# First attention's score matmuls over 64 rows, and both maximum matmuls of a step ahead of its weighing

## The chip, the cores and the metric

The kernel runs on all 8 cores of one Trainium2 chip, one batch element on each, with no traffic between cores. A time is that of the slowest core, in microseconds (us). TensorE (PE) multiplies, VectorE (DVE) reduces and combines, ScalarE (ACT) takes exponentials and copies, GpSimd (POOL) does elementwise work, and SyncE (SP) issues transfers.

## What is computed

Two layers of gated cross attention and a mixture of experts, for each core on x of 256 x 128 and a context of 1601 x 128. The change lies in the first layer's attention:

```python
qh, kh, vh = split_heads(layernorm(x) @ Wq + bq), split_heads(ctx @ Wk + bk), split_heads(ctx @ Wv + bv)  # 16 heads of 8
attn = softmax(einsum('bhnc,bhmc->bhnm', qh, kh) / sqrt(8), axis=-1)
out = einsum('bhnm,bhmc->bhnc', attn, vh)
x = x + tanh(g_xattn[0]) * (out.reshape(b, n, 128) @ Wo + bo)
```

Then come the first experts (two of 8 per row, with a router), a second cross attention with one head of 128 and an additive bias, and the second experts.

## The kernel before

First attention goes through 8 units: 2 tiles of 128 queries times 4 groups of 4 heads. A unit's keys and queries are stacked on partitions: each head takes 32 of the 128 rows (high and low fp16 halves of 8 channels in four parts), and `qst[:, g, h, :]` holds head h's queries in its own 32 rows and zeros in the others. So one matmul over 128 rows gives one head's scores, and one with four heads side by side as its moving operand gives all four.

For each unit the scores are computed twice. First with queries on partitions (`s1`, L667: one head, 512 of the keys; `s1_rest`, L672: the last 65 keys of all four heads), only for their maximum: VectorE reduces each bank (L913, L917). `split_max` (L927) gathers the maxima, `put_max` transposes them on TensorE (L676), and ScalarE writes them into a spare row of the queries (L522), so that the second computation subtracts them. Then with keys on partitions (`s2`, L685): 13 tiles of 128 keys in 7 pairs, all four heads in 512 columns, a tile to a bank of 512. ScalarE takes the exponential of a pair (L539) into `probs`, and `weigh` (L699) multiplies it with the values, a head at a time, into 9 columns of the array.

`attention0` writes the order by hand. A step is one pair of one unit: its `s2`, then of the next unit's maxima as many as `PACE` says (2, 2, 2, 2, 3, 1, 2), half of them ahead of the `weigh` of the pair before and half behind it. `put_max` of the next unit follows the last `s2` of a unit. `keep_out` (L534) and `turn_out` (L705) take a unit's result out. Every engine runs its part of this one list in its order.

Results pass through rings: three single banks `pA` (maxima, transposes and, later, the experts' second products), two double banks `pB` (`s2`, `put_max`) and one bank `pO` (the weighing). A matmul waits until the bank's user of three (or two) before is done.

SyncE stacks the keys and queries of the four groups by transfers (L376); the first `s1` of a group waits for them (`q_staged`, `k_staged`). GpSimd meanwhile splits the experts' weights into fp16 halves (L453, L455, L457: 12 pieces), in the same list. The first query tile's next norm is in it as well: `norm` at the start of unit 5, its root on GpSimd (L444), `finish` on VectorE (L873 to L878) in step 5 of unit 6, its transpose (L647) in step 6 and the router's first product (L727) in unit 7.

Of the kernel before, what the change touches and what calls it, by code (L numbers as in the profile page):

```python
# [8 lines left out]
HEADS, HD = 16, 8  # L9
EXPERTS, HID = 8, 512  # L10
PART = 128
# [3 lines left out]
BANK = 512  # L15
CHUNKS = [(c, min(BANK, CTX - c)) for c in range(0, CTX, BANK)]
KEY_PIECES = ((0, BANK), (BANK, 2 * BANK), (2 * BANK, CTX))
GH = 4
GROUPS = HEADS // GH
ROWS = PART // GH  # L20
PARTS = ROWS // HD
UNITS = QT * GROUPS
VALUES = ((0, 8), (8, KT - 1), (KT - 1, KT))
WEIGHS = ((0, 6), (6, 10), (10, KT))
PAIRS = -(-KT // 2)
# [49 lines left out]

def maxima(i):

    chunks = [("s1", i, h, c) for c in range(len(CHUNKS) - 1) for h in range(GH)]
    return chunks + [("s1_rest", i), ("split_max", i)]


# [7 lines left out]
def attention0(splits):  # L89

    steps, queue = [], [step for i in range(1, UNITS) for step in maxima(i)][sum(PACE[-2:]):]
    for n in range(UNITS * PAIRS):
        i, p = divmod(n, PAIRS)
        steps.append(("s2", i, p))
        if p == PAIRS - 1 and i < UNITS - 1:
            steps.append(("put_max", i + 1))
        if p == 2 and i:
            steps.append(("turn_out", i - 1))
        if i == GROUPS and p in (3, 4):
            steps.append((("turn_attn", 0), ("project", 0))[p - 3])  # L100
        steps += FIRST_TILE.get((i, p), [])
        if i == UNITS - 2 and p < QT:
            steps.append(("scale_side", p))
        steps += splits[n * len(splits) // (PAIRS * (UNITS - 1)):(n + 1) * len(splits) // (PAIRS * (UNITS - 1))]
        others, queue = queue[:PACE[p]], queue[PACE[p]:]
        steps += others[:len(others) // 2]
        if n:
            steps.append(("weigh",) + divmod(n - 1, PAIRS))
        if p == 0 and i:
            steps.append(("keep_out", i - 1))  # L110
        steps += others[len(others) // 2:]
    return steps


# [115 lines left out]
def flamingo(nc, io, out):  # L230
    fp32, fp16, u32 = mybir.dt.float32, mybir.dt.float16, mybir.dt.uint32
    ALU, ACT, AX = mybir.AluOpType, mybir.ActivationFunctionType, mybir.AxisListType
    ctx = ExitStack()
    with ctx:
# [38 lines left out]
        kst = sb("kst", [PART, GROUPS, KT * PART], fp16)  # L273
        qst = sb("qst", [PART, GROUPS, GH, SEQ], fp16)
# [5 lines left out]
        probs = [sb(f"probs{r}", [PART, 2 * BANK]) for r in range(3)]  # L280
# [61 lines left out]
        a_full, a_done = sem("a_full"), sem("a_done")  # L342
        b_full, b_done = sem("b_full"), sem("b_done")
# [24 lines left out]
        def unit_rows(i):  # L368

            r, g = divmod(i, GROUPS)  # L370
            return slice(r * PART, (r + 1) * PART), g

        def stack(eng, dst, sources, signal):

            for p, src in enumerate(sources, 1):
                eng.dma_start(dst[p:PART:PARTS], src).then_inc(signal, 16)  # L376

# [102 lines left out]
        def _(act):  # L480
# [3 lines left out]
            for step in PLAN.steps:  # L484
                kind, *a = step
                if ring_of(step) == "B":
                    act.wait_ge(b_full, PLAN.unit(step))
                    banks = pB[(PLAN.unit(step) - 1) % 2]
                elif ring_of(step) == "C" and (kind != "up" or a[-1] == HC - 1):
                    act.wait_ge(c_full, PLAN.unit(step))  # L490
                    bank = pC[(PLAN.unit(step) - 1) % 4]
                if kind == "keys0":
                    c, = a
                    c0, w = CHUNKS[c]
# [5 lines left out]
                elif kind == "keys1":  # L500
                    c0 = 2 * BANK * a[0]
                    w = min(2 * BANK, CTX - c0)
                    act.activation(k1T[:, c0:c0 + w], banks[:, 0:w], ACT.Identity, bias=bcol[:, 3:4]).then_inc(b_done, 1)
                elif kind == "values":
                    l, n = a
                    t0, t1 = VALUES[n]
                    m, kr = t1 - t0, tile_rows(t0)
# [3 lines left out]
                    src = banks[0:kr, 0:m * DIM].rearrange("p (t d) -> p t d", t=m)  # L511
# [5 lines left out]
                elif kind == "put_max":  # L517

                    cols, g = unit_rows(a[0])
                    for h in range(GH):  # L520
                        p = ROWS * h
                        last = act.activation(qst[p:p + 1, g, h, cols], banks[p:p + 1, 0:PART], ACT.Identity,  # L522
                                              scale=1 / MAX_SCALE)
                    last.then_inc(b_done, 1)
                elif kind == "keep_out":
                    i, = a
# [8 lines left out]
                elif kind == "s2":  # L535
                    i, p = a
                    m, kr = len(pair_tiles(p)), tile_rows(2 * p)

                    act.activation(probs[(i * PAIRS + p) % 3][0:kr, 0:m * BANK], banks[0:kr, 0:m * BANK],  # L539
                                   ACT.Exp, scale=HD ** -0.5).then_inc(b_done, 1)  # L540
                elif kind == "up" and a[-1] == HC - 1:
                    l, e, r, _ = a
                    n = hid_count(l, e, r)
# [43 lines left out]
        def _(pe):  # L587
# [3 lines left out]
            for step in PLAN.steps:  # L591
# [64 lines left out]
                elif kind == "s1":  # L656
# [7 lines left out]
                        pe.wait_ge(pad_in, 16)  # L664
                    elif i == h == 0:
                        pe.wait_ge(k_staged[0][c], 16 * (PARTS - 1))
                    mm(bank[:, 0:w], qst[:, g, h, cols], kst[:, g, c0:c0 + w], start=True, stop=True).then_inc(a_full, 1)  # L667
                elif kind == "s1_rest":
                    cols, g = unit_rows(a[0])
                    c0, w = CHUNKS[-1]  # L670
# [6 lines left out]
                elif kind == "s2":  # L677
# [4 lines left out]
                        pe.wait_ge(b_done, PLAN.unit(("put_max", i)))  # L682
                    for k, t in enumerate(pair_tiles(p)):
                        kr = tile_rows(t)
                        last = mm(banks[0:kr, k * BANK:(k + 1) * BANK], kst[:, g, t * PART:t * PART + kr],  # L685
                                  qst[:, g, :, cols], start=True, stop=True)
                    last.then_inc(b_full, 1)
                elif kind == "weigh":
                    i, p = a
# [5 lines left out]
                    for k, t in enumerate(pair_tiles(p)):  # L695
                        kr = tile_rows(t)
                        for h in range(GH):
                            o = k * BANK + h * PART
                            last = mm(pO[ROWS * h:ROWS * h + HD + 1, 0:PART], vst[0:kr, t, g * GH + h, :],  # L699
                                      probs[(i * PAIRS + p) % 3][0:kr, o:o + PART], start=(t == 0), stop=(t == KT - 1))  # L700
                    if p == PAIRS - 1:
# [385 lines left out]
```

## Time and profile before

| | |
|---|---|
| median of 3 runs | 206.8 us (206.28 to 208.64) |
| span of the profiled execution, slowest of 8 cores | 203.8 us (cores: 200.7 to 203.8) |
| busy: TensorE | 175.0 us, 86% |
| busy: VectorE | 153.6 us, 75% |
| busy: ScalarE | 124.3 us, 61% |
| busy: GpSimd | 102.8 us, 50% |
| mean granted TensorE clock, by core | 0.950 to 0.983 |

The span runs from the first to the last instruction of one execution. Busy times are modelled for TensorE, where matmuls overlap, so starts are read there rather than lengths. All times in the rows are of the slowest core, core 1, from the start of its span. First attention runs from about 19 to 121 us, the experts of the first layer follow, then second attention and the last experts.

### The profile page before, as it was taken

The page shows a single profiled execution, that of the slowest core. Times are in us where ns is not written, and L with a number is a line of the kernel's source. Part 1 is how long each engine was busy: PE and PEld are TensorE (multiplying, and loading weights), DVE is VectorE, ACT ScalarE, POOL GpSimd, SP SyncE. Part 2 cuts the span into 40 slices and gives each one's busy share as a digit, 9 for nine tenths or more (in the row PEclk, how much of TensorE's full clock was granted, in tenths as well). Part 3 has the DMA queues.
Part 4 walks back from the last instruction along what each step waited for, and adds up shares of the span by engine and source line. Part 5 has one row for each costly group of instructions (what it writes and reads, how often), then busy time and mean ns, then how long its engine had stood idle before and what let it go on. Part 6 is the DMA issues. An engine that isn't in the chain of part 4 may idle for free.

```text
span 203.8 us, 5303 instructions; the slowest of 8 cores (200.7 to 203.8 us)
## 1 busy us (share of the span) xinstructions
PE 175.0 (86%) x2112; PEld 110.8 (54%) x2112; DVE 153.6 (75%) x377; ACT 124.3 (61%) x279; POOL 102.8 (50%) x86
## 2 busy tenths in 40 slices
PE   7479988889999999999993998889499869969994
PEld 4136553334343434434331458778378739959883
DVE  2655888689797979897897455788978689389785
ACT  2146346676867677768771699658437225776980
POOL 2500008999999995079999002836311110382270
PEclk9999999999999999999999799999999996999999
DMA  5912489839943442000000000000000000000000
GB/s 92 277 60 65 117 209 283 326 112 302 324 164 104 154 154 79 31 3 0 3 2 0 3 0 3 2 3 5 0 0 3 2 0 3 0 0 3 3 14 16
DMA packets 4984, 14.89 MB, mean 73 GB/s; under 512 B 1024, under 2 KB 1968, under 8 KB 4928
## 3 DMA queue, kind: packets, MB, share of 16 engines
q1 hardware_dynamic: 4816, 13.92, 22.4%
q0 software_dynamic: 144, 0.64, 1.1%
q8 instruction: 17, 0.28, 0.6%
q14 instruction: 7, 0.06, 0.1%
HBM read 12.40 MB, written 0.13 MB: 61 GB/s over the span
## 4 chain that ended last, share of the span: by engine, by line
PE 47%; DVE 12%; ACT 10%; issue 9%; SPq 8%; DMA 7%; POOL 5%; POOLq 0%; DVEq 0%; ACTq 0%
PE pO L699 10%; PE pB L685 10%; PE pA L667 8%; SPq L376 6%; POOL probs L470 5%; DMA qst<-sc 5%; PE pB L727 4%; PE pA L745 3%; ACT qst L522 3%; DMA ctxT<-in_ctxT 3%; PE pO L788 3%; ACT probs L539 3%; DVE probs L960 2%; PE pA L769 2%; SPq L382 2%
## 5 line engine op out<-in xcount | busy, mean ns | idle before, releaser
L913 DVE TENSOR_REDUCE mxp<-pA 128x1 f32<-128x512 f32 x96 | 64.0, 689 | 15.2 <-PE pA L667 14.3
L539 ACT ACTIVATE probs<-pB 128x1024 f32<-128x1024 f32 (+1 forms) x56 | 53.6, 963 | 27.2 <-PE pB L685 26.1
L470 POOL TENSOR_SCALAR probs<-staging 128x512 f16<-128x512 f32 x33 | 24.6, 749 | 47.0 <-ACT staging L549 45.1
L549 ACT ACTIVATE staging<-pB,rest 128x128 f32<-128x128 f32 x132 | 36.3, 399 | 16.1 <-PE pB L727 16.0
L667 PE MATMUL pA<-kst,qst 128*128 128x512 f16 x96 | 35.6, 383 | 1.6 <-DMA qst<-sc 1.0
L685 PE MATMUL pB<-qst,kst 128*128 128x512 f16 (+1 forms) x104 | 32.4, 388 | 3.5 <-ACT qst L522 3.5
L699 PE MATMUL pO<-probs,vst 128*9 128x128 f32 (+1 forms) x832 | 33.4, 275 | 0.4 <-ACT probs L539 0.3
L745 PE MATMUL pA<-w2hi,probs 128*128 128x128 f16 (+1 forms) x264 | 27.0, 218 | 2.4 <-DVE probs L960 1.6
L699 PEld LDWEIGHTS pO<-probs,vst 128*9 128x9 f32 (+1 forms) x832 | 17.1, 90 | 21.8 <-issue 12.9
L960 DVE SCALAR_TENSOR_TENSOR probs<-staging,probs 128x512 f16<-128x512 f32 x33 | 23.7, 721 | 3.2 <-POOL probs L470 3.0
L727 PE MATMUL pB<-y16hi,w1hi 128*128 128x128 f16 x132 | 23.7, 219 | 0.8 <-ACT staging L549 0.8
L745 PEld LDWEIGHTS pA<-w2hi,probs 128*128 128x128 f16 x264 | 21.1, 98 | 4.7 <-issue 2.4
L727 PE MATMUL pB<-y16lo,w1hi 128*128 128x128 f16 x132 | 23.7, 219 | 0.0
L727 PE MATMUL pB<-y16hi,w1lo 128*128 128x128 f16 x132 | 23.7, 219 | 0.0
L745 PE MATMUL pA<-w2lo,probs 128*128 128x128 f16 (+1 forms) x132 | 23.5, 217 | 0.0
L453 POOL TENSOR_SCALAR w1hi<-staging 128x1536 f16<-128x1536 f32 (+1 forms) x6 | 8.4, 1398 | 23.5 <-DMA staging<-in_w_split 23.5
L667 PEld LDWEIGHTS pA<-kst,qst 128*128 128x128 f16 x96 | 9.6, 100 | 16.1 <-issue 7.8
L457 POOL TENSOR_TENSOR w1lo<-staging,w1hi 128x1536 f16<-128x1536 f32 (+1 forms) x6 | 17.7, 2944 | 0.5
L457 POOL TENSOR_TENSOR w2lo<-staging,w2hi 128x1536 f16<-128x1536 f32 (+2 forms) x6 | 16.7, 2786 | 0.5
L455 POOL TENSOR_SCALAR staging<-staging 128x1536 f32<-128x1536 f32 (+3 forms) x12 | 16.4, 1368 | 1.0
L444 POOL TENSOR_TENSOR rst<-vpe,neghalf 128x1 f32<-128x1 f32 (+1 forms) x7 | 4.7, 677 | 22.4 <-DVE vpe L862 22.4
L685 PEld LDWEIGHTS pB<-qst,kst 128*128 128x128 f16 (+1 forms) x104 | 8.9, 99 | 10.6 <-ACT qst L522 5.2
(157 smaller groups left out, 276.1 us busy)
## 6 DMA issues: line engine op xcount, KB each, us to landing
staging<-in_w_split SPq DMA_DIRECT2D x9, 768.0 KB, 7.4
sc<-in_side SPq DMA_DIRECT2D x2, 800.5 KB, 7.6
ctxT<-in_ctxT SPq DMA_DIRECT2D x3, 256.0 KB, 6.5
qst<-sc SPq DMA_DIRECT2D x12, 64.0 KB, 4.3
kst<-khi SPq DMA_DIRECT2D x6, 100.1 KB, 7.9
staging<-in_w_split SPq DMA_DIRECT2D x1, 528.0 KB, 9.9
staging<-in_w_split SPq DMA_DIRECT2D x1, 516.0 KB, 3.7
staging<-in_w_split SPq DMA_DIRECT2D x1, 512.0 KB, 3.5
```

The costliest lines, as they stand in the source:

```text
L455: pool.tensor_scalar(src, src, W_SCALE, 0.0, ALU.mult, ALU.add).then_inc(w_scaled, 1)
L457: pool.tensor_tensor(split_half(n, 1), src, split_half(n, 0), ALU.subtract).then_inc(lo_ready, 1)
L470: pool.tensor_scalar(hid16[k][0], hid[k], HID_SCALE[l], 0.0, ALU.mult, ALU.add).then_inc(hid_hi, 1)
L539: act.activation(probs[(i * PAIRS + p) % 3][0:kr, 0:m * BANK], banks[0:kr, 0:m * BANK], ACT.Exp, scale=HD ** -0.5).then_inc(b_done, 1)
L549: last = act.activation(hid[(n - 1) % HIDS][:, cols], bank[:, cols], ACT.Silu if l == 0 else ACT.Gelu, scale=UNSCALE, bias=rb1[:, c:c + 1] ...
L667: mm(bank[:, 0:w], qst[:, g, h, cols], kst[:, g, c0:c0 + w], start=True, stop=True).then_inc(a_full, 1)
L685: last = mm(banks[0:kr, k * BANK:(k + 1) * BANK], kst[:, g, t * PART:t * PART + kr], qst[:, g, :, cols], start=True, stop=True)
L699: last = mm(pO[ROWS * h:ROWS * h + HD + 1, 0:PART], vst[0:kr, t, g * GH + h, :], probs[(i * PAIRS + p) % 3][0:kr, o:o + PART], start=(t == ...
L727: last = mm(bank[:, t * PART:(t + 1) * PART], w1_16[wh][:, c0:c0 + PART], y16[yh][:, r * PART:(r + 1) * PART], start=(n == 0), stop=(n == ...
L745: last = mm(bank[:, 0:n], h16[hh][:, c * PART:(c + 1) * PART], w2_16[wh][:, c0:c0 + n], start=((c, hh, wh) == terms[0]), stop=((c, hh, wh) ...
L913: v.reduce_max(mxp[i % 2][:, h, c:c + 1], bank[:, 0:CHUNKS[c][1]], axis=AX.X).then_inc(a_done, 1)
L960: v.scalar_tensor_tensor(hid16[k][1], hid[k], HID_SCALE[l], hid16[k][0], op0=ALU.mult, op1=ALU.subtract).then_inc(hid_lo, 1)
```

## The change

It has two parts. In the score matmuls of first attention only the half of the array in which the heads lie takes part: `s1` of head h reads rows 0 to 63 (heads 0 and 1) or 64 to 127 (heads 2 and 3), and `s2` of a key tile becomes two matmuls, each over 64 rows with the 256 columns of two heads. The first goes to the first bank of the double bank and the second to the second, so that a bank then holds two heads of both key tiles; ScalarE and `weigh` address it so. `s1_rest` keeps its 128 rows. And the order changes: the heads of `s1` come as 0, 2, 1, 3, and all of a step's `others` stand ahead of `weigh` and `keep_out`.

```diff
--- before.py
+++ after.py
@@ -19,6 +19,7 @@
 GROUPS = HEADS // GH
 ROWS = PART // GH
 PARTS = ROWS // HD
+PAIR_ROWS, PAIR_COLS = 2 * ROWS, 2 * PART
 UNITS = QT * GROUPS
 VALUES = ((0, 8), (8, KT - 1), (KT - 1, KT))
 WEIGHS = ((0, 6), (6, 10), (10, KT))
@@ -75,7 +76,7 @@
 
 def maxima(i):
 
-    chunks = [("s1", i, h, c) for c in range(len(CHUNKS) - 1) for h in range(GH)]
+    chunks = [("s1", i, h, c) for c in range(len(CHUNKS) - 1) for h in (0, 2, 1, 3)]
     return chunks + [("s1_rest", i), ("split_max", i)]
 
 
@@ -103,12 +104,11 @@
             steps.append(("scale_side", p))
         steps += splits[n * len(splits) // (PAIRS * (UNITS - 1)):(n + 1) * len(splits) // (PAIRS * (UNITS - 1))]
         others, queue = queue[:PACE[p]], queue[PACE[p]:]
-        steps += others[:len(others) // 2]
+        steps += others
         if n:
             steps.append(("weigh",) + divmod(n - 1, PAIRS))
         if p == 0 and i:
             steps.append(("keep_out", i - 1))
-        steps += others[len(others) // 2:]
     return steps
 
 
@@ -369,6 +369,10 @@
 
             r, g = divmod(i, GROUPS)
             return slice(r * PART, (r + 1) * PART), g
+
+        def pair_rows(n):
+
+            return slice(n * PAIR_ROWS, (n + 1) * PAIR_ROWS)
 
         def stack(eng, dst, sources, signal):
 
@@ -536,8 +540,9 @@
                     i, p = a
                     m, kr = len(pair_tiles(p)), tile_rows(2 * p)
 
-                    act.activation(probs[(i * PAIRS + p) % 3][0:kr, 0:m * BANK], banks[0:kr, 0:m * BANK],
-                                   ACT.Exp, scale=HD ** -0.5).then_inc(b_done, 1)
+                    dst, src = (b[0:kr, :].rearrange("p (n c) -> p n c", n=GH // 2)[:, :, 0:m * PAIR_COLS]
+                                for b in (probs[(i * PAIRS + p) % 3], banks))
+                    act.activation(dst, src, ACT.Exp, scale=HD ** -0.5).then_inc(b_done, 1)
                 elif kind == "up" and a[-1] == HC - 1:
                     l, e, r, _ = a
                     n = hid_count(l, e, r)
@@ -664,7 +669,9 @@
                         pe.wait_ge(pad_in, 16)
                     elif i == h == 0:
                         pe.wait_ge(k_staged[0][c], 16 * (PARTS - 1))
-                    mm(bank[:, 0:w], qst[:, g, h, cols], kst[:, g, c0:c0 + w], start=True, stop=True).then_inc(a_full, 1)
+
+                    rows = pair_rows(h // 2)
+                    mm(bank[:, 0:w], qst[rows, g, h, cols], kst[rows, g, c0:c0 + w], start=True, stop=True).then_inc(a_full, 1)
                 elif kind == "s1_rest":
                     cols, g = unit_rows(a[0])
                     c0, w = CHUNKS[-1]
@@ -682,8 +689,11 @@
                         pe.wait_ge(b_done, PLAN.unit(("put_max", i)))
                     for k, t in enumerate(pair_tiles(p)):
                         kr = tile_rows(t)
-                        last = mm(banks[0:kr, k * BANK:(k + 1) * BANK], kst[:, g, t * PART:t * PART + kr],
-                                  qst[:, g, :, cols], start=True, stop=True)
+                        for n in range(GH // 2):
+
+                            o, rows = n * BANK + k * PAIR_COLS, pair_rows(n)
+                            last = mm(banks[0:kr, o:o + PAIR_COLS], kst[rows, g, t * PART:t * PART + kr],
+                                      qst[rows, g, 2 * n:2 * n + 2, cols], start=True, stop=True)
                     last.then_inc(b_full, 1)
                 elif kind == "weigh":
                     i, p = a
@@ -695,7 +705,7 @@
                     for k, t in enumerate(pair_tiles(p)):
                         kr = tile_rows(t)
                         for h in range(GH):
-                            o = k * BANK + h * PART
+                            o = h // 2 * BANK + k * PAIR_COLS + h % 2 * PART
                             last = mm(pO[ROWS * h:ROWS * h + HD + 1, 0:PART], vst[0:kr, t, g * GH + h, :],
                                       probs[(i * PAIRS + p) % 3][0:kr, o:o + PART], start=(t == 0), stop=(t == KT - 1))
                     if p == PAIRS - 1:
```

On TensorE, steps 2 to 6 of unit 0 and the start of unit 1 (L685 and L699 are `s2` and `weigh`, L667 and L672 the maxima of the next units, L676 `put_max`). Before:

```order
L667 MATMUL pA<-kst,qst 128x512
L685 MATMUL pB<-qst,kst 128x512 x2
L667 MATMUL pA<-kst,qst 128x512
L699 MATMUL pO<-probs,vst 9x128 x8
L672 MATMUL pA<-kst,qst 128x65 x4
L685 MATMUL pB<-qst,kst 128x512 x2
L699 MATMUL pO<-probs,vst 9x128 x8
L667 MATMUL pA<-kst,qst 128x512
L685 MATMUL pB<-qst,kst 65x512
L676 MATMUL pB<-second,mw 128x128
L667 MATMUL pA<-kst,qst 128x512
L699 MATMUL pO<-probs,vst 9x128 x8
```

After, the same stretch (now L695 and L709 are `s2` and `weigh`, L674 and L679 the maxima, L683 `put_max`):

```order
L695 MATMUL pB<-qst,kst 128x256 x4
L674 MATMUL pA<-kst,qst 128x512
L679 MATMUL pA<-kst,qst 128x65 x4
L709 MATMUL pO<-probs,vst 9x128 x8
L695 MATMUL pB<-qst,kst 128x256 x4
L674 MATMUL pA<-kst,qst 128x512
L709 MATMUL pO<-probs,vst 9x128 x8
L695 MATMUL pB<-qst,kst 65x256 x2
L683 MATMUL pB<-second,mw 128x128
L674 MATMUL pA<-kst,qst 128x512 x2
L709 MATMUL pO<-probs,vst 9x128 x8
```

The rest's four matmuls of 65 columns and the single maximum matmul behind them, which in unit 0 is the first of a group whose transfers it waits for, each moved ahead of a weighing. Where two maxima stood on either side of a weighing, they stand together ahead of it. On VectorE the order of kinds of operations is the same as before.

## Rows read from the trace of the kernel before

**Rows 1.** The page: TensorE's share, and the chain that ended last, by engine.
```profile
PE 175.0 (86%) x2112; PEld 110.8 (54%) x2112; DVE 153.6 (75%) x377; ACT 124.3 (61%) x279; POOL 102.8 (50%) x86
PE 47%; DVE 12%; ACT 10%; issue 9%; SPq 8%; DMA 7%; POOL 5%; POOLq 0%; DVEq 0%; ACTq 0%
```

**Rows 2.** Windows, busy us of each engine: two units of 10.87 us, a stretch of the experts.
```profile
core 1: us, PE busy (x) PEld busy (x) DVE busy (x) ACT busy (x) POOL busy (x), PEclk, DMA share, GB/s
53.55:64.42 10.87, 10.53 (x136) 4.36 (x137) 8.93 (x17) 7.87 (x12) 10.54 (x7) 1.00 0.51 175
86.48:97.35 10.87, 10.52 (x136) 4.36 (x136) 9.30 (x20) 7.87 (x12) 9.45 (x7) 1.00 0.01 2
135.00:160.00 25.00, 21.38 (x290) 18.38 (x291) 20.66 (x64) 15.27 (x49) 7.98 (x12) 1.00 0.01 2
```

**Rows 3.** Groups by line in the unit 53.55 to 64.42: reductions and exponentials.
```profile
line engine op names shapes xcount | busy us, mean ns | idle before us <-releasers
L913 DVE TENSOR_REDUCE mxp<-pA 128x1 f32<-128x512 f32 x13 | 8.8, 691 | 2.0 <-PE pA L667 1.9
L539 ACT ACTIVATE probs<-pB 128x1024 f32<-128x1024 f32 x6 | 6.1, 1025 | 2.9 <-PE pB L685 2.8
```

**Rows 4.** Timeline of TensorE, one step and the rest's matmuls.
```profile
start us, us, engine line op out<-in xcount [idle before <-releaser]
59.30 0.39 PE L667 MATMUL pA<-kst,qst 128*128 128x512 f16 x1
59.53 0.59 PE L685 MATMUL pB<-qst,kst 128*128 128x512 f16 x2
59.96 0.38 PE L667 MATMUL pA<-kst,qst 128*128 128x512 f16 x1
60.27 0.62 PE L699 MATMUL pO<-probs,vst 128*9 128x128 f32 x16
60.83 0.30 PE L672 MATMUL pA<-kst,qst 128*128 128x65 f16 x4
60.96 0.59 PE L685 MATMUL pB<-qst,kst 128*128 128x512 f16 x2
```

**Rows 5.** Timeline of ScalarE and TensorE at the turn between two units.
```profile
61.59 1.69 ACT L539 ACTIVATE probs<-pB 128x1024 f32<-128x1024 f32 x2 [0.41 <-PE pB L685]
...
63.18 1.09 ACT L522 ACTIVATE qst<-pB 1x128 f16<-1x128 f32 x4
...
64.42 0.38 PE L685 MATMUL pB<-qst,kst 128*128 128x512 f16 x1 [0.32 <-ACT qst L522]
```

**Rows 6.** Timeline of TensorE where unit 2's first maximum matmul waits for transfers.
```profile
38.72 0.62 PE L699 MATMUL pO<-probs,vst 128*9 128x128 f32 x16
40.32 0.38 PE L667 MATMUL pA<-kst,qst 128*128 128x512 f16 x1 [0.98 <-DMA qst<-sc]
...
42.68 0.59 PE L685 MATMUL pB<-qst,kst 128*128 128x512 f16 x2 [0.57 <-ACT qst L522]
```

**Rows 7.** Timeline of GpSimd, VectorE and TensorE: root, finish and transpose of the norm.
```profile
75.87 3.11 POOL L457 TENSOR_TENSOR w1lo<-staging,w1hi 128x1536 f16<-128x1536 f32 x1
87.57 0.56 POOL L444 TENSOR_TENSOR rst<-vpe,neghalf 128x1 f32<-128x1 f32 x1 [8.60 <-DVE vpe L862]
...
104.95 3.10 POOL L457 TENSOR_TENSOR w2lo<-staging,w2hi 128x1536 f16<-128x1536 f32 x1
...
105.51 2.55 DVE L873 SCALAR_TENSOR_TENSOR nt<-rst,vpe 128x1 f32<-128x1 f32 x1
...
108.29 0.78 DVE L876 TENSOR_TENSOR rr<-nt,rst 128x1 f32<-128x1 f32 x1
109.10 1.17 DVE L878 TENSOR_SCALAR y<-xres,mv,rr 128x128 f32<-128x128 f32 x1
...
110.27 2.12 POOL L457 TENSOR_TENSOR w2lo<-staging,w2hi 128x1024 f16<-128x1024 f32 x1
...
110.41 0.30 PE L647 MATMUL pA<-second,y 128*128 128x128 f32 x1 [3.62 <-DVE y L878]
```

**Rows 8.** Window of 112 to 114, and TensorE's timeline in it.
```profile
112.00:114.00 2.00, 2.00 (x22) 1.38 (x21) 0.56 (x3) 1.02 (x1) 0.40 (x1) 0.50 0.00 0
...
113.88 1.02 PE L685 MATMUL pB<-qst,kst 128*128 128x512 f16 x2
```

**Rows 9.** Groups by line, 15.9 to 18.7: full-array fp32 matmuls of 128 columns.
```profile
L634 PE MATMUL pB<-second,ctxT 128*128 128x128 f32 x24 | 2.9, 277 | 0.0
```

## The prediction

> **What bounds the kernel now.** Read the page's shares first [rows 1]: TensorE is busy 86% of the span and half of the chain that ended last. The chain has three stages: to 40.3 us it follows SyncE's queue and a transfer, from 42.68 to 108.2 it repeats itself every 10.87 us, and then come the end of first attention and the experts. The change touches only first attention. Its six middle units (a unit is 128 queries and 4 heads) stand in the windows [rows 2]: one of 10.87 us has TensorE busy 10.5, VectorE 8.9, ScalarE 7.9. So TensorE sets the pace, and VectorE is next, 1.9 us behind. One step in the timeline [rows 4] shows what TensorE pays from start to start: 0.23 for a maximum matmul (512 columns), 0.43 for two score matmuls of 512, 0.31 for the second maximum matmul, and 0.56 for the weighing: 1.53 in all. The 0.31 is 0.22 of columns and 0.09 to go over to the weighing's narrow tiles. VectorE needs 2 x 0.68 = 1.36 for the two reductions of that step [rows 3].
>
> **What the change removes.** A score matmul of 128 rows and 512 columns becomes two of 64 rows and 256 columns, on the upper and the lower half of the array and into different banks. The first question is whether the halves run side by side. No row of before has row tiles; the nearest has column tiles. The weighing's 16 records take 0.56 [rows 4], 0.035 each, where full-array fp32 matmuls of as many columns take 2.9/24 = 0.12 [rows 9]. So this kernel's narrow tiles overlap 3.4-fold, their weight loads included. From that side the two score tiles of a step go from 0.43 to 0.22; the other bound is no overlap, 0.43. I take 0.22. A maximum matmul alone costs its 0.22 as before; two side by side on different halves, 0.22 for both instead of 0.44. The new order puts head 3 with 0 and head 2 with 1, always different halves. A step is then s2 0.22, two maxima 0.22, 0.09, weighing 0.56: 1.09 instead of 1.53. That is below VectorE's 1.36, so VectorE becomes the bound inside a unit, and TensorE waits for one of three banks (pA).
>
> The Trainium skill (TensorEngine Tiling (Array Packing), Key Properties) says that changing the tiling mode drains the engine. This case's trace agrees [rows 4], with a small price: 0.09 on entering the weighing. If a whole drain stood there and at the rest, 0.2 each as by the tail of a record behind its columns, a unit would be 10.3 and the time about 204.5.
>
> The change adds such switches: maxima to the 65-column rest, and around each of the two transposes, five per unit. Bounds: nothing, or twice the 0.09. I take 0.1 each; only the one at the rest lies on the path below.
>
> **The new unit, walked.** Zero is the first score matmul of a unit.
> - Scores 0.22, then a maximum matmul, seen by VectorE 0.40 later (its row is 0.38 long [rows 4]): 0.62. Four reductions follow back to back, 4 x 0.683 = 2.73: at 3.35 the bank comes free for which step 2's second maximum waits.
> - From there TensorE: that matmul 0.22, 0.09, weighing 0.55, scores 0.22: 4.45; a whole step 1.09, to 5.54; then maximum 0.22, switch 0.1, rest 0.13 [rows 4], 0.09 and weighing 0.55: the scores of step 5 start at 6.6.
> - From there ScalarE: 0.42 until it sees them, exponential 1.03 [rows 3], that of step 6 0.6, four copies of the maxima 1.09, and 0.15 plus small gaps until the next unit's scores: 3.3 (the same chain now, 61.59 to 64.42 with a wait in it [rows 5]).
>
> That makes 9.9 instead of 10.87: 0.97 less per unit. Of the possible 1.9, half goes to the turn between two units, where VectorE has no bank to read while the maxima are copied. With free switches and full overlap it is 9.6; with switches of 0.2 on every step some 10.4.
>
> **What it pays for the order.** In step 5 of a unit the only maximum matmul was behind the weighing and is now ahead of it. In unit 0 that matmul waits for a transfer [rows 6]: now the weighing is done from 38.72 and the matmul starts when the data land, at 40.32; after, the weighing (0.09 + 0.55), and behind it the last scores and the transposed maxima, wait with it. Costs 0.65: unit 1 starts at 43.35 instead of 42.68. Whatever is faster ahead of 40.3 is lost in this wait, since SyncE's queue is not changed.
>
> **How much reaches the end.** Units 1 to 4 give 4 x 0.97 = 3.9. Unit 4 has 0.8 us more work on VectorE (projection), which TensorE's time hid almost wholly and VectorE's doesn't: 0.3 lost. Unit 5's start, where the norm is, comes 3.9 - 0.65 - 0.3 = 2.95 earlier. GpSimd waits there: its weight splits had ended at 79.0 and it idled 8.6 us for that norm [rows 7], so it has room and moves by the same 2.95. After the norm VectorE gains 0.97 in unit 5, less 0.5 for the norm's own operations, and 0.4 in unit 6: 0.9. Now look at the finish of the norm [rows 7]: a 128x1 operation takes 2.55 us. It starts 0.56 behind a 3.10 us GpSimd subtraction and ends with it; the next two end with the following GpSimd operations. So these three of VectorE's operations each wait for the GpSimd operation that runs.
>
> With 0.9 of lead the first of them comes 0.3 ahead of the subtraction instead of 0.56 behind it, waits for the scaling before it, and the second waits for the subtraction: one GpSimd operation of 1.04 is out of the chain. The transpose at 110.41 comes 2.95 + 1.0 = 3.95 earlier (2.95 if the lead is under 0.56).
>
> The last unit has no maxima. Behind the 3.6 us in which TensorE waited, the granted clock is 0.50 for 112 to 114 us [rows 8], the lower of its two levels (1.2 GHz), and the chain runs through two pairs of score matmuls of about 0.86 each (a row gives 1.02 with its 0.15 tail): 2 x 0.43 saved. Later ScalarE's exponentials of 1.03 bound it. I add 0.15: 1.0 (bounds 0.4 and 1.6). Behind it the experts start when the last unit is out: GpSimd's last split ends at 112.4 [rows 7], after at 109.4, still some 9 us ahead. Everything then moves as one.
>
> **Sum.** 3.95 + 1.0 = 4.95. The profiled execution's span is 203.8 and goes to about 198.9. The three runs have their median at 206.8, 3.0 above the span, for what lies around it; nothing of that changes. So 201.9.
>
> **Rivals.**
> - *The halves overlap only partly.* For: no row of before shows row tiles, and each pair of matmuls needs four weight loads where two were. Price: scores of a step 0.43 again. Three of them lie in the walked path: 9.9 + 0.6 = 10.5, four units give 1.5, less 0.95 is 0.5 at the norm; lead under 0.56, last unit 0.4: 206.8 - 0.9 = 205.9, about the same.
>  The Trainium skill (TensorE: Matmul & The Clock Gate, The mechanism) says that a weight load overlaps a running matmul only if its row group differs; by it the second tile's load would stand free behind the first tile's matmul, which is this rival. The weighing's records at 0.035 us speak against it.
> - *No overlap, and the switches are paid (slower).* The array takes all matmuls of 64 rows one after another. Then a unit keeps TensorE's 10.87 and adds three switches of 0.1: 11.2. Six units: +1.9, and +0.65 at the transfer: 209.3. Decides if scores and maxima together stay at 0.86 a step. Against: the 3.4-fold overlap of column tiles.
> - *VectorE is luckier.* If a unit comes to 9.6 and the lead passes 1.6, a second GpSimd operation leaves the chain: unit 5 comes 4.15 earlier, plus 2.0, plus 1.2: 199.5.
>
> A fall of the clock in the middle units is no case of its own: in the experts' stage TensorE is busy 86% at a granted clock of 1.00 [rows 2], and here it would be at 75 to 80%. If it did fall, the low-clock steps would go the way of the partial-overlap rival.
>
> **Numbers.** Forecast 0.56, partial overlap 0.20, slower 0.13, luckier 0.11. Its own range goes with the unit at 9.6 to 10.3: 200.3 to 204. The whole range leaves out the slower case and the tail of the luckier: 199.5 to 206.5. This kernel can tell about 1% from no change, 2.1 us. Faster by over 1%: 0.56 + 0.11 + 0.04 of the partial case = 0.71; within 1%: 0.16; slower: 0.13.
>
> **What would show it.** In the profile after: score matmuls of 64 rows at a pitch of 0.05 us, four within 0.22; step 1.37 in the middle of a unit with VectorE's reductions back to back and TensorE waiting for them; units of 9.9; unit 1 starting at 43.3, not 42.7; the norm at 84.4 instead of 87.3; the transpose of the finish at 106.5; half-clock steps shorter by 0.4. A pitch of 0.11 for every 256 columns would break the first step and with it the forecast; a unit above 10.5 with overlap shown would mean that switches cost more than 0.1.

## The result, and the profile after

The changed kernel takes 204.65 us (median of 4 runs, 204.36 to 204.94); the kernel before, on the same chip, 207.33 (4 runs, 206.28 to 208.64). The ratio is 0.986, with a 95% interval of 0.981 to 0.991: 1.4% faster, by 2.7 us of the 4.95 forecast. The profiled execution has a span of 202.2 us (cores: 198.6 to 202.2), 1.6 less than before. Its slowest core is core 0; where nothing else is said, its rows are read here.

From its page, the answers to [rows 1], with the granted clock of both kernels in 40 slices, before first:

```profile
PEclk9999999999999999999999799999999996999999
```
```profile
PE 171.8 (85%) x2216; PEld 112.9 (56%) x2216; DVE 151.3 (75%) x377; ACT 123.6 (61%) x279; POOL 103.3 (51%) x86
PEclk9999997599999999999985999999699997978999
PE 51%; DVE 16%; ACT 13%; issue 9%; POOL 5%; DMA 3%; SPq 0%; POOLq 0%; DVEq 0%; ACTq 0%
```

TensorE's busy time fell by only 3.2 us. VectorE's share of the chain rose from 12 to 16%. And the clock line has five dips where that of before, on its slowest core, had two: around 35, 106, 142, 167 and 180 us. The mean clock of a core, 0.950 to 0.983 before, is now 0.923 to 0.957.

Windows answering to [rows 2] and [rows 8]: a middle unit (62.96 to 72.60) and four of the dips:

```profile
core 0: us, PE busy (x) PEld busy (x) DVE busy (x) ACT busy (x) POOL busy (x), PEclk, DMA share, GB/s
32.00:40.00 8.00, 7.68 (x85) 3.01 (x89) 5.21 (x9) 4.57 (x5) 7.75 (x5) 0.57 1.01 338
62.96:72.60 9.64, 9.07 (x148) 4.27 (x149) 8.31 (x17) 7.73 (x12) 9.31 (x6) 1.00 0.42 138
106.00:110.00 4.00, 4.00 (x45) 2.10 (x45) 1.28 (x5) 1.14 (x2) 2.94 (x2) 0.50 0.00 0
142.00:146.00 4.00, 3.92 (x30) 3.39 (x30) 2.69 (x8) 0.52 (x2) 0.00 (x0) 0.57 0.00 0
166.00:170.00 4.00, 3.97 (x25) 3.96 (x26) 3.62 (x18) 1.68 (x3) 0.00 (x0) 0.57 0.00 0
```

The unit takes 9.64 instead of 10.87, at the full clock. Of the four dips, two lie in code that the change doesn't touch.

TensorE's timeline in that unit answers to [rows 4]:

```profile
start us, us, engine line op out<-in xcount [idle before <-releaser]
67.02 0.39 PE L695 MATMUL pB<-qst,kst 64*128 64x256 f16 x4
67.25 0.38 PE L674 MATMUL pA<-kst,qst 64*128 64x512 f16 x2
67.56 0.62 PE L709 MATMUL pO<-probs,vst 128*9 128x128 f32 x16
68.12 0.39 PE L695 MATMUL pB<-qst,kst 64*128 64x256 f16 x4
```

From start to start: 0.23 for the four score matmuls, 0.31 for two maxima on different halves (0.22 and 0.09 for going over), 0.56 for the weighing: 1.10, where the forecast had 1.09. VectorE's reductions in this unit answer to [rows 3], and they stand almost back to back now, 1.3 us of idle time instead of 2.0:

```profile
L923 DVE TENSOR_REDUCE mxp<-pA 128x1 f32<-128x512 f32 x13 | 8.3, 683 | 1.3 <-PE pA L674 1.2
```

**Where the time went.** One core's end says little, so a few landmarks are followed on all 8 cores. Each entry is a mean over the cores of the start of one instruction, in us:

| landmark | before | after | difference | forecast |
|---|---|---|---|---|
| unit 1's maxima are transposed (`put_max`) | 40.03 | 41.07 | +1.04 | +0.65 |
| root of the norm, GpSimd (`rst`) | 86.73 | 83.31 | -3.42 | -2.95 |
| first operation of its finish (`nt`) | 104.68 | 99.18 | -5.50 | -3.85 |
| its transpose | 109.58 | 105.02 | -4.56 | -3.95 |
| ScalarE's table load at the end of first attention | 121.33 | 115.68 | -5.65 | -4.95 |
| span | 202.95 | 200.40 | -2.55 | -4.95 |

The table load marks the end of the changed code. First attention gained more than was forecast. Behind it, where both kernels run the same instructions, after takes 84.72 us and before 81.62: 3.10 us are lost there.

### The profile page after: what moved, and what is told of

It reads as the page before. It is cut to its first block, busy times and chain, and to the rows that moved or that the text cites. A ratio compares the mean times of both kernels' runs of the same rounds, so it can differ in the third digit from the quotient of the medians.

```text
span 202.2 us, 5511 instructions; the slowest of 8 cores (198.6 to 202.2 us)
## 1 busy us (share of the span) xinstructions
PE 171.8 (85%) x2216; PEld 112.9 (56%) x2216; DVE 151.3 (75%) x377; ACT 123.6 (61%) x279; POOL 103.3 (51%) x86
## 4 chain that ended last, share of the span: by engine, by line
PE 51%; DVE 16%; ACT 13%; issue 9%; POOL 5%; DMA 3%; SPq 0%; POOLq 0%; DVEq 0%; ACTq 0%
PE pO L709 9%; PE pA L674 8%; PE pB L695 7%; ACT probs L545 7%; POOL probs L474 5%; PE pB L737 5%; PE pA L755 3%; ACT qst L526 3%; DMA ctxT<-in_ctxT 3%; PE pO L798 3%; PE pB L639 3%; PE pA L623 3%; DVE probs L970 2%; DVE mxp L923 2%; PE pA L779 2%
## 5 line engine op out<-in xcount | busy, mean ns | idle before, releaser
L923 DVE TENSOR_REDUCE mxp<-pA 128x1 f32<-128x512 f32 x96 | 61.1, 684 | 13.5 <-PE pA L674 12.9
L709 PE MATMUL pO<-probs,vst 128*9 128x128 f32 (+1 forms) x832 | 35.5, 288 | 0.3
L755 PE MATMUL pA<-w2hi,probs 128*128 128x128 f16 (+1 forms) x264 | 28.2, 223 | 2.2 <-DVE probs L970 1.6
L674 PE MATMUL pA<-kst,qst 64*128 64x512 f16 x96 | 27.2, 397 | 1.1 <-DVE mxp L923 1.0
L709 PEld LDWEIGHTS pO<-probs,vst 128*9 128x9 f32 (+1 forms) x832 | 17.7, 92 | 14.8 <-issue 8.5
L695 PE MATMUL pB<-qst,kst 64*128 64x256 f16 (+1 forms) x208 | 22.3, 288 | 4.0 <-ACT qst L526 4.0
L737 PE MATMUL pB<-y16hi,w1hi 128*128 128x128 f16 x132 | 24.8, 225 | 0.8 <-ACT staging L554 0.8
L737 PE MATMUL pB<-y16hi,w1lo 128*128 128x128 f16 x132 | 24.8, 225 | 0.0
L737 PE MATMUL pB<-y16lo,w1hi 128*128 128x128 f16 x132 | 24.8, 225 | 0.0
L695 PEld LDWEIGHTS pB<-qst,kst 64*128 64x128 f16 (+1 forms) x208 | 6.7, 96 | 17.4 <-issue 10.4
L737 PEld LDWEIGHTS pB<-y16hi,w1hi 128*128 128x128 f16 x132 | 13.4, 102 | 1.5 <-ACT staging L554 0.9
```

What stands on the lines that cost most here:

```text
L674: mm(bank[:, 0:w], qst[rows, g, h, cols], kst[rows, g, c0:c0 + w], start=True, stop=True).then_inc(a_full, 1)
L695: last = mm(banks[0:kr, o:o + PAIR_COLS], kst[rows, g, t * PART:t * PART + kr], qst[rows, g, 2 * n:2 * n + 2, cols], start=True, stop=True)
L737: last = mm(bank[:, t * PART:(t + 1) * PART], w1_16[wh][:, c0:c0 + PART], y16[yh][:, r * PART:(r + 1) * PART], start=(n == 0), stop=(n == ...
L755: last = mm(bank[:, 0:n], h16[hh][:, c * PART:(c + 1) * PART], w2_16[wh][:, c0:c0 + n], start=((c, hh, wh) == terms[0]), stop=((c, hh, wh) ...
L923: v.reduce_max(mxp[i % 2][:, h, c:c + 1], bank[:, 0:CHUNKS[c][1]], axis=AX.X).then_inc(a_done, 1)
```

## The experiments

Each kernel is the changed one with the edit shown, unless its diff is said to stand on before. In the clock experiments and in those of the last group, TensorE gets additional matmuls whose results nothing reads; no other computation is changed. Where landmarks are compared they are the same means over 8 cores.

### Which part carries the gain

**The order of before, with row tiles.**

```diff
-        steps += others
+        steps += others[:len(others) // 2]
...
+        steps += others[len(others) // 2:]
```

The heads of the maxima stay 0, 2, 1, 3; only their place in the step is the old one.

> The changed kernel with its row tiles, but with the old order: half of a step's maximum matmuls ahead of the weighing and half behind. If the row tiles carry the gain and the order is worth little inside a unit: units of 9.6 to 9.9 us against 9.64, unit 1 starting no later than before because the weighing is not behind the transfer, time within 1.5 us of the changed kernel's 204.65. If the two maxima must stand side by side for TensorE to get under VectorE's reductions, a step has two more switches of tile shape and 0.11 us more of columns: units of 10.2 or more and about 206 us.

202.2 us against 208.4: ratio 0.967 (0.959 to 0.976). So the old order is not only as good, it is better, and by more than was expected: a unit takes 9.56, `put_max` stands at 40.01, first attention ends at 113.94, 1.7 us ahead of the changed kernel. Behind it another 1.8 us are gained in unchanged code (82.87 instead of 84.72), which belongs to the clock, below. TensorE's timeline, core 1, shows why separating the two maxima costs nothing:

```profile
63.70 0.39 PE L675 MATMUL pA<-kst,qst 64*128 64x512 f16 x1
63.71 0.49 PE L696 MATMUL pB<-qst,kst 64*128 64x256 f16 x3
63.94 0.38 PE L675 MATMUL pA<-kst,qst 64*128 64x512 f16 x1
64.04 0.27 PE L696 MATMUL pB<-qst,kst 64*128 64x256 f16 x1
64.24 0.62 PE L710 MATMUL pO<-probs,vst 128*9 128x128 f32 x16
```

A maximum matmul on one half runs beside score matmuls on the other; two maxima and four scores have gone by in 0.54 us, as in the changed kernel. Overlap needs only neighbours on different halves, and the old order has them.

**The order alone**, on before, with its heads still 0, 1, 2, 3:

```diff
-        steps += others[:len(others) // 2]
+        steps += others
...
-        steps += others[len(others) // 2:]
```

> The kernel before with only the new order, full 128-row matmuls of 512 columns. If the row tiles carry the gain: TensorE still pays 1.5 us a step, units stay at 10.8 to 10.9, and the weighing behind unit 2's transfer costs 0.65, so 207 to 208.5 us. If the order carries it: units under 10.4 and a time near 205.

208.61 against 208.4: 1.002 (0.999 to 1.005). Units of 10.89, `put_max` 0.25 later. The order by itself brings nothing.

**Two maxima on the same half.**

```diff
-    chunks = [("s1", i, h, c) for c in range(len(CHUNKS) - 1) for h in (0, 2, 1, 3)]
+    chunks = [("s1", i, h, c) for c in range(len(CHUNKS) - 1) for h in (0, 2, 3, 1)]
```

> The changed kernel with heads of the maxima in the order 0, 2, 3, 1, so that the two maximum matmuls of a step always lie on the same half of the array. If two maxima on different halves run side by side and this pays: a pair costs 0.44 instead of 0.22, five times a unit. TensorE waits for VectorE in most steps, so I expect units of 9.7 to 9.9 instead of 9.64 and at most 1 us in the time. If side by side matmuls of the maxima were what the unit needs: units at 10.3 or more, 2 to 3 us slower. If halves did not overlap for 512 columns at all, nothing changes, in starts of the matmuls neither.

205.4 against 208.4: 0.982 (0.974 to 0.990), with units of 9.85. Two of its cores had a long stretch at half clock in unit 1, so core 2 is read:

```profile
67.32 0.39 PE L695 MATMUL pB<-qst,kst 64*128 64x256 f16 x4
67.56 0.59 PE L674 MATMUL pA<-kst,qst 64*128 64x512 f16 x2
68.08 0.62 PE L709 MATMUL pO<-probs,vst 128*9 128x128 f32 x16
```

The pair now takes 0.52 from its start to the weighing instead of 0.31, the 0.21 of one matmul's columns: on one half they run one after the other. That costs only 0.2 us a unit, since VectorE hides the rest.

**Row tiles for the scores alone, and for the maxima alone.** The first:

```diff
-                    mm(bank[:, 0:w], qst[rows, g, h, cols], kst[rows, g, c0:c0 + w], ...)
+                    mm(bank[:, 0:w], qst[:, g, h, cols], kst[:, g, c0:c0 + w], ...)
```

> The changed kernel with only the scores over 64 rows; the maximum matmuls over all 128 rows again. TensorE's step is then 0.22 + 0.44 + 0.09 + 0.56 and one more switch of tile shape, about 1.4 us, just above VectorE's 1.36. If the prices taken from the step add up like this: units of 9.9 to 10.2 us. If the scores alone carry the whole gain: 9.64 as in the changed kernel. If the half clock in unit 0 (all eight cores of the changed kernel, none of before) hangs on TensorE having less to do there, some cores still show it.

205.43 against 208.26: 0.987 (0.983 to 0.991), units of 10.20. The second is on before, with the new order:

```diff
-                    mm(bank[:, 0:w], qst[:, g, h, cols], kst[:, g, c0:c0 + w], ...)
+                    rows = slice(h // 2 * 64, h // 2 * 64 + 64)
+                    mm(bank[:, 0:w], qst[rows, g, h, cols], kst[rows, g, c0:c0 + w], ...)
```

> The kernel before with the new order and only the maximum matmuls over 64 rows in pairs on different halves; the scores over 128 rows and 512 columns. TensorE's step: 0.43 + 0.22 + 0.09 + 0.56 and a switch, 1.4 us. If the prices add up: units of 9.9 to 10.3. If the maxima's overlap gives nothing, units stay at 10.88 as with the new order alone.

210.19 against 208.26: 1.008 (1.005 to 1.011), with units of 11.0. Here the expectation missed. The timeline of core 1 shows what was left out of it:

```profile
59.54 0.61 PE L685 MATMUL pB<-qst,kst 128*128 128x512 f16 x2
60.08 0.39 PE L667 MATMUL pA<-kst,qst 64*128 64x512 f16 x2
60.40 0.62 PE L699 MATMUL pO<-probs,vst 128*9 128x128 f32 x16
60.96 0.60 PE L685 MATMUL pB<-qst,kst 128*128 128x512 f16 x2
```

The two score matmuls take 0.54 to the next start, 0.11 over their columns' 0.43: going from 128 rows to 64. The kernel of scores alone pays the same at 62.71 to 63.04, 0.33 for scores of 0.23:

```profile
62.71 0.39 PE L695 MATMUL pB<-qst,kst 64*128 64x256 f16 x4 [0.44 <-ACT qst L526]
63.04 0.60 PE L674 MATMUL pA<-kst,qst 128*128 128x512 f16 x2
63.57 0.41 PE L709 MATMUL pO<-probs,vst 65*9 65x128 f32 x8
```

Row tiles for the maxima alone save 0.22 where two stand together and pay about 0.11 of it for going over. Where one stands alone they save nothing and still pay. Step by step against the order alone (core 1 of both): three steps with a pair are 0.10 to 0.12 shorter, the step with the rest's matmuls is 0.21 longer, the one with a single maximum 0.10, the one with the transpose of the result 0.13: 0.11 longer in all. The changed kernel has scores and maxima both on 64 rows, so this price is gone between them. Each part needs the other.

### What the order costs at the transfer

```diff
-        steps += others
+        first = 0 if n == 5 else len(others)
+        steps += others[:first]
...
+        steps += others[first:]
```

> The changed kernel with only step 5 of unit 0 in the old order: its weighing ahead of the maximum matmul that waits for the transfer. If that wait costs what the prediction said, unit 1's scores start about 0.6 us earlier relative to the landing, everything up to the norm's transpose 0.6 earlier. If the delay seen in unit 1 comes from half-clock stretches in unit 0 instead, cores with such a stretch still start unit 1 later than 42.7. The time: 0 to 1 us faster; a later half-clock stretch can hide it.

204.46 against 208.4: 0.978 (0.972 to 0.984). In step 5 of unit 0 the weighing is ahead of the waiting matmul again. `put_max` comes 0.59 earlier than after (40.48), the norm 0.49 and the end of first attention 0.55. That looks like the forecast's +0.65, but it does not show that price: none of this kernel's cores waits for the transfer at that matmul, only one of after's does, and the cores of this one execution reach `put_max` anywhere from 39.03 to 42.53. Whether the whole time gains, the intervals don't tell.

### The clock

**Fill the waits of TensorE**, in the changed kernel and, with 33 in place of 42, in before:

```diff
+                    for _ in range({('m0', (0,)): 42, ('a1', (0,)): 20, ('a1', (1,)): 4, ('m1', (0,)): 15, ('m1', (1,)): 10}.get((what, tiles), 0)):
+                        mm(bank[:, 0:BANK // 2], warm16[:, 0:PART], warm16[:, 0:BANK // 2], start=True, stop=True)
...
+                    if i == p == 0:
+                        for _ in range(10):
+                            mm(banks[:, 0:BANK // 2], warm16[:, 0:PART], warm16[:, 0:BANK // 2], start=True, stop=True)
```

They stand ahead of five waits for a norm's finish (the transposes of the norm in first attention, m0, and of the two later layers' norms, a1 and m1) and ahead of unit 0.

> The changed kernel with idle time of TensorE filled by matmuls of ones into the bank that is overwritten next: 42 ahead of the norm's transpose in first attention, 20, 4, 15 and 10 ahead of the four later transposes, 10 ahead of unit 0's scores; results do not change. Theory: the half-clock stretches behind these waits took back the gain of the faster units. Then the granted clock is 1.00 nearly throughout, the time from the activation-table load at the end of first attention to the end of the span is 81 us instead of 84 to 85.5, and the time is 199 to 201 us. Rival: the clock falls for another reason or costs nothing on the path: 204 to 205 us.

> The kernel before with the same filling (33 matmuls ahead of the norm's transpose). If half-clock stretches are what divides the forecast from the result: before gains less from it than the changed kernel, 204 to 205.5 us, and the difference of the two filled kernels is 4 to 6 us, near the forecast 4.9. If the difference stays at 2.7 us, the clock is not what took the rest.

After filled: 198.82 against 208.22, ratio 0.957 (0.951 to 0.964). Before filled: 203.76, 0.980 (0.972 to 0.989), a little more gain than expected. From the end of first attention to the end of the span the means are now both 81.25 us to within 0.02, with all cores between 81.2 and 81.3 (a core without a fall and without the filling takes 80.9). With the clock held, the part that isn't changed takes the same time in both, and the kernels differ by 203.76 - 198.82 = 4.94 us (the intervals leave about 2 us either way). That this is the forecast's 4.95 is in part luck: over the 8 cores the mean span differs by 6.1 us (200.37 and 194.28), and it is the slowest cores that stand 4.9 apart.

Core 2 in before, after and after filled, each for 26 us from 43 us behind its table load, so that all three start at the same place of the unchanged code:

```profile
165.93:191.93 26.00, 21.95 (x312) 20.23 (x311) 21.39 (x74) 18.29 (x56) 8.07 (x12) 1.00 0.01 2
```
```profile
157.54:183.54 26.00, 21.95 (x259) 20.30 (x258) 19.48 (x67) 15.37 (x48) 8.47 (x11) 0.87 0.00 1
```
```profile
154.15:180.15 26.00, 24.25 (x331) 22.11 (x330) 21.20 (x74) 17.94 (x55) 8.37 (x11) 1.00 0.01 1
```

The granted clock is the first number behind the busy times: 1.00, 0.87, 1.00. TensorE is busy for 21.95 us in before and in after alike, but gets through 312 matmuls in the one and 259 in the other. (The 331 of the third include filling ones.)

**Fill only the wait in first attention** (m0, 42 matmuls):

> The changed kernel with the filling ahead of the norm's transpose in first attention alone. If only that stretch is removed: from transpose to the table load 9 us instead of 10.6, and what follows starts 1.5 us earlier but falls to half clock at the later waits in some cores: 202 to 204.5 us.

202.42 against 208.22: 0.975 (0.969 to 0.982). In its profiled execution cores 0 to 3 show a granted clock of 0.81 from about 149 us to the end (and 0.50 for 3.4 us of it), so only cores 4 to 7 are read. Transpose to table load takes 8.9 there (mean 8.89 over all cores) instead of 10.66: running the last unit at half clock costs 1.8 us. Before filled and before give 9.58 and 11.75. The rest of the loss stayed where it was, behind first attention.

### GpSimd, and the finish of the norm

```diff
-        if i == UNITS - 2 and p < QT:
+        if i == UNITS - 1 and p < QT:
...
-        steps += splits[n * len(splits) // (PAIRS * (UNITS - 1)):(n + 1) * len(splits) // (PAIRS * (UNITS - 1))]
+        steps += splits[n * len(splits) // (PAIRS * (UNITS - 2)):(n + 1) * len(splits) // (PAIRS * (UNITS - 2))]
```

> The changed kernel with GpSimd's 12 weight splits spread over 42 steps instead of 49, so that ten of them instead of eight stand ahead of the norm's root, and the two scalings of the side input moved to the last unit. GpSimd then doesn't idle 5 us ahead of the root. If the finish of the norm waits for GpSimd's long subtractions, as forecast, it now falls on other operations: transpose 2 to 4 us earlier than 105 and time 1 to 4 us less. If it waits for something else, the transpose stays within 0.5 us of 105.

201.79 against 208.22: 0.972 (0.963 to 0.980). GpSimd's splits now end as the finish begins, and the scaling of the side input, two operations of about 1.6 us, runs beside it in their place. The root comes 4.7 later, behind more splits, and yet the finish begins as early as after and takes 3.5 instead of 5.8 us: the transpose is at 102.61, 2.4 earlier. On core 1 `nt` is free of GpSimd, but `rr` still ends with the first scaling and `y`, 1.62 us long, 0.1 behind the second:

```profile
99.09 3.19 POOL L479 TENSOR_SCALAR sc<-sc,beta 128x1601 f32<-128x1601 f32 x2
99.52 1.18 DVE L886 TENSOR_TENSOR rr<-nt,rst 128x1 f32<-128x1 f32 x1
```

What the 2.4 us were is in the timeline of GpSimd and VectorE of the changed kernel, core 1, which answers to [rows 7]:

```profile
98.61 1.47 POOL L459 TENSOR_SCALAR staging<-staging 128x1536 f32<-128x1536 f32 x1
98.65 1.44 DVE L883 SCALAR_TENSOR_TENSOR nt<-rst,vpe 128x1 f32<-128x1 f32 x1
100.16 3.09 POOL L461 TENSOR_TENSOR w2lo<-staging,w2hi 128x1536 f16<-128x1536 f32 x1
100.31 2.96 DVE L886 TENSOR_TENSOR rr<-nt,rst 128x1 f32<-128x1 f32 x1
103.22 1.04 POOL L457 TENSOR_SCALAR w2hi<-staging 128x1024 f16<-128x1024 f32 x1
103.30 1.04 DVE L888 TENSOR_SCALAR y<-xres,mv,rr 128x128 f32<-128x128 f32 x1
104.48 0.45 PE L652 MATMUL pA<-second,y 128*128 128x128 f32 x1 [4.57 <-DVE y L888]
```

Three VectorE operations, two of them on a single column, each end within 0.1 us of the end of the GpSimd operation beside them. The Trainium skill (SBUF — State Buffer, SBUF: two separate sides) says that VectorE and GpSimd share a pair of ports under an exclusive lock, held for the whole instruction, and that a VectorE operation with two SBUF inputs wants it. This trace agrees for `nt` and `rr`, which read two SBUF tensors and take 1.44 and 2.96 us.

### A faster version

**Row tiles, old order, waits filled:** the edits of the first experiment and of the filled kernel together.

> Row tiles with the old order and the filled waits (42, 20, 4, 15, 10 and 10 matmuls). If the new order costs time of its own, as the 202.2 us of the old order against 204.65 suggests, this is faster than the filled kernel with the new order, 198.8 us: by 0.65 at unit 2's transfer, 0.08 in each of six units and 0.7 at the norm's finish, so 196.5 to 198 us. If that difference was the half clock alone, both are the same within 0.5 us.

197.3 us against 208.13: ratio 0.951 (0.945 to 0.956), the fastest version of this study, 5% under before. **With the early splits too** (and 18 matmuls at m0):

> The same with GpSimd's splits spread over 42 steps and the side's scaling in the last unit, 18 filling matmuls ahead of the norm's transpose. If the finish of the norm waits for GpSimd, its transpose comes 1.5 to 3 us earlier than in the run without the early splits, and the time is 194.5 to 197 us. If the earlier transpose is taken back behind it, by the last unit's ScalarE work or by the end of GpSimd's splits, less than 0.5 us is left.

198.1 against 208.13: 0.953 (0.948 to 0.958). The splits bring nothing more here, against the expectation: from `nt` to the transpose it takes 4.4 instead of 5.4 us, but the transpose comes only 0.2 earlier. The waits for GpSimd moved instead of going away. Core 0:

```profile
76.88 3.10 POOL L462 TENSOR_TENSOR w1lo<-staging,w1hi 128x1536 f16<-128x1536 f32 x1
78.16 1.97 DVE L960 SCALAR_TENSOR_TENSOR xres<-oproj,tgate,xin 128x128 f32<-128x128 f32 x1
```

The projection in unit 4, which takes 0.41 undisturbed, takes 1.97 and ends 0.15 us behind the subtraction, and the root (mean of 8 cores) is at 88.64 instead of 82.31.

## Why the prediction was right in its direction and short by half

The time of 204.65 us lies in the whole range that was given, 199.5 to 206.5, but outside the forecast's own, 200.3 to 204. By the time alone the rival of partial overlap (205.9) is nearer than the forecast (201.9); only the rows tell that the forecast's mechanism is the one that acts, and that something else took its gain.

**The halves run side by side: right.** Four score matmuls take 0.23 with their four weight loads, and a step without a wait 1.10 (forecast 1.09). The Trainium skill (TensorE: Matmul & The Clock Gate, The mechanism) says a weight load overlaps a running matmul only if its row group differs; the rival that drew a full price per half from it, 205.9 us, would have had 0.43 here, and falls: no load stands in the open in this trace. The rival of no overlap falls with it; same_half shows that only matmuls on one half are serial.

**Switches: right in size.** The two single-part kernels gave 0.10 and 0.11 between 128 and 64 rows, forecast 0.1.

**The unit: right in kind, 0.26 too long.** 9.64 instead of 9.9. In the walk from the first score matmul, step 3's scores end at 4.3 (walked: 4.45), step 5's start at 6.48 (6.6), and the rest takes 3.16 (3.3). Unit 4 took 10.57, a gain of 0.63, as 0.97 - 0.3 says. A unit of 9.6 was what the luckier rival asked for; its lead of 1.6 us over the subtraction was missed by 0.1, below.

**The order's price: right in size, but only on a core that waits.** On core 1 of before `put_max` starts 0.43 us behind the waiting matmul of [rows 6] (40.32); on core 5 of after it is 1.08, which is 0.65 more, as forecast:

```profile
40.75 0.27 PE L676 MATMUL pB<-second,mw 128*128 128x128 f32 x1
```
```profile
40.39 0.37 PE L674 MATMUL pA<-kst,qst 64*128 64x512 f16 x1 [1.93 <-DMA qst<-sc]
...
41.47 0.33 PE L683 MATMUL pB<-second,mw 128*128 128x128 f32 x1
```

But [rows 6] is the slowest core's. Of before only cores 1 and 7 wait there, of after only core 5; on the others the data are in time, and the place of the weighing costs nothing. The mean of `put_max` moved by 1.04 for another reason: between 31 and 41 us all cores of after have a stretch at half clock and none of before has. With the unit's start filled, `put_max` is at 39.87, no later than in before.

**The norm:** -3.42 where three units of 1.23 and one of 0.63, less 1.04, make 3.28.

**The finish: right in its chain, wrong in its lead.** As forecast, the first operation now waits for the scaling and the second for the whole subtraction. Its lead over the subtraction was 1.5 us, not 0.3, since units 5 and 6 gained 2.1 and not 0.9; but only one GpSimd operation left the chain, so most of that was handed back: 4.90 us from `nt` to transpose became 5.84. Net 1.14 for a forecast 1.0.

**The last unit: right.** 1.09 for 1.0 (and 0.70 between the two filled kernels, at the full clock). The steps at half clock are shorter as said ([rows 8] has 1.02 for a pair):

```profile
109.75 0.61 PE L695 MATMUL pB<-qst,kst 64*128 64x256 f16 x4
110.28 1.04 PE L709 MATMUL pO<-probs,vst 128*9 128x128 f32 x16
```

**The step that failed: "Everything then moves as one".** It priced 81.6 us of unchanged code at nothing. At the table load the changed kernel was 5.65 us ahead, and 3.10 of that went to TensorE's clock behind it. The loss in a core, worked out as the time below full clock weighted by what is missing, is 8.5 to 15.4 us over the whole span of after and 3.4 to 10.2 of before; behind the table load it is 3.4 to 5.1 on every core of after, and 0 to 3.4 in before, where five cores lose nothing. Filling the waits brings that second part to 0.3 at most and makes the unchanged part equal in both. So the clock as the cause of the 3.10 is shown. The forecast looked at the clock only where it thought TensorE would get less busy, the middle units, and there it holds at 1.00 (from 46 to 100 us on every core); it did not ask which waits *further on* had got away without a fall.

**What stays open** is why the same wait is sometimes followed by a fall. TensorE's rows of core 2, before and then after, have the same wait for the same operation:

```profile
169.30 0.30 PE L647 MATMUL pA<-second,y 128*128 128x128 f32 x1 [1.94 <-DVE y L878]
170.90 0.92 PE L776 MATMUL pA<-second,sc 128*128 128x128 f32 x5 [0.26 <-ACT sc L564]
```
```profile
160.90 0.30 PE L652 MATMUL pA<-second,y 128*128 128x128 f32 x1 [1.94 <-DVE y L888]
162.51 1.33 PE L786 MATMUL pA<-second,sc 128*128 128x128 f32 x5 [0.25 <-ACT sc L569]
```

Behind it the five matmuls take 0.92 in the one and 1.33 in the other. Even within one run it goes both ways: in the old order with row tiles cores 1 and 3 need 80.9 us for the unchanged part and core 0 84.3. Windows there, again 26 us from 43 us behind the table load, core 0 and then core 1:

```profile
158.39:184.39 26.00, 21.94 (x258) 20.28 (x258) 19.46 (x67) 15.33 (x48) 8.47 (x11) 0.87 0.00 1
```
```profile
155.82:181.82 26.00, 21.94 (x312) 20.20 (x312) 21.41 (x74) 18.28 (x56) 8.07 (x12) 1.00 0.01 2
```

The same stage of the program ran at 0.87 in the one and at full clock in the other. And the order alone, without any row tiles, has three cores with 85.1 to 85.2 us there and three with 80.9. So row tiles neither suffice for a fall nor are they needed. The moment at which a wait comes may; no experiment here shifted the waits alone, so this is not shown.

## What to carry to other kernels

Contractions over 64 rows are worth having when their neighbours lie on the other half and stay on 64 rows themselves; one part alone pays 0.1 us at each change of shape and can lose. Follow a gain by landmarks to the end of the program on all cores, rather than trusting that unchanged code keeps its time. And where the engine that bounds the kernel waits 1 to 4 us several times, price the clock behind each wait in both directions, by a pair of kernels with those waits filled: that pair told the change's own worth (4.9 us by the times, 6.1 by the mean of the cores) from what the clock took behind it (3.1). And look at all cores before a wait of the slowest one is priced: here it was that of two in eight.

## What was not expected of the hardware

- Waits of 0.7 to 2.4 us of TensorE in the experts and second attention are followed by half clock in some cores and not in others; filling five waits and one start with matmuls that nothing reads took 2.0% off the kernel before, and brought the changed one from a ratio of 0.986 to 0.957.
- VectorE operations on one column of 128 took 1.4 to 3.0 us beside GpSimd, and moving GpSimd's work earlier moved that cost to another place.
- Cores 0 to 3 ran one execution at a granted clock of 0.81 for most of its last 50 us, a level between the two others.
